# One exponential for both heads' score tiles, and the residual add after the layernorm on one engine

**Profile.** The page is one execution under the profiler, slowest core; times in us unless marked ns, Lnnn a source line. Parts: engine busy times, 40 slices in busy tenths (PEclk is TensorE's granted clock), DMA queues, the critical chain, the costliest instruction groups (busy, mean ns, idle before and its releaser), DMA issues.

```text
span 8210.0 us, 86763 instructions; the slowest of 8 cores (8152.6 to 8210.0 us)
## 1 busy us (share of the span) xinstructions
PE 5284.5 (64%) x27392; PEld 2903.5 (35%) x27392; DVE 2758.0 (34%) x4161; ACT 2824.5 (34%) x3259; POOL 511.7 (6%) x644
## 2 busy tenths in 40 slices
PE   5777787487466666654447777764865666666643
PEld 2444544233233333332124445442322333333321
DVE  3333332313333333333333333323133333333333
ACT  3434443311433333333134434433114333333331
POOL 0000000100100000001100000001000000000011
PEclk8777766687666666657657777777886666666576
DMA  3223222111122222111132222221112222111112
GB/s 37 18 18 26 18 18 18 12 12 13 13 11 12 12 14 12 7 10 11 27 58 18 18 25 19 18 18 13 12 13 14 11 12 14 11 11 7 10 11 49
DMA packets 244288, 139.97 MB, mean 17 GB/s; under 512 B 210946, under 2 KB 211074, under 8 KB 243842
## 3 DMA queue, kind: packets, MB, share of 16 engines
q1 hardware_dynamic: 21634, 33.72, 11.8%
q0 software_dynamic: 222208, 100.70, 9.2%
HBM read 117.59 MB, written 16.78 MB: 16 GB/s over the span
## 4 chain that ended last, share of the span: by engine, by line
PE 49%; ACT 14%; DVE 14%; DMA 11%; issue 8%; POOL 2%; DVEq 0%; ACTq 0%; POOLq 0%; SPq 0%
PE ps L114 26%; PE psa L114 13%; PE psb L114 11%; DMA TF<-TF 9%; ACT BCb L114 9%; DVE TF L114 5%; ACT XT L114 4%; POOL X L114 2%; DVE TBF L114 2%; DVE CH L114 2%; DVE XN L114 1%; DVE QST L114 1%; DVE BCb L114 1%; DVE ODD L114 1%; DVE WP L114 1%
## 5 line engine op out<-in xcount | busy, mean ns | idle before, releaser
L114 ACT ACTIVATE BCb<-psa 128x1024 bf16<-128x1024 f32 (+1 forms) x1088 | 1058.3, 973 | 2224.7 <-PE psb L114 2069.8
L114 PE MATMUL ps<-BCb,VST 128*65 128x256 bf16 x6400 | 1238.4, 375 | 346.9 <-DVE BCb L114 324.5
L114 PEld LDWEIGHTS ps<-BCb,VST 128*65 128x65 bf16 x6400 | 985.3, 158 | 595.5 <-issue 431.8
L114 DVE RECIPROCAL TF<-ps 1x512 f32<-1x512 f32 x256 | 858.1, 3352 | 893.7 <-PE ps L114 561.3
L114 ACT ACTIVATE BCb<-psb 128x1024 bf16<-128x1024 f32 (+1 forms) x1088 | 1055.5, 970 | 70.9 <-PE psb L114 53.1
L114 PE MATMUL ps<-XN,WP 128*128 128x512 bf16 x3072 | 865.4, 443 | 41.2 <-DVE CH L114 18.5
L114 PE MATMUL ps<-IDENTB,BA 128*128 128x128 bf16 x1024 | 129.5, 307 | 739.8 <-ACT BA L114 619.5
L114 PE MATMUL psa<-QST,KST 65*128 65x256 bf16 x2048 | 385.0, 322 | 234.7 <-ACT BCb L114 185.2
L114 PE MATMUL psa<-XN,WP 128*128 128x512 bf16 (+1 forms) x1280 | 447.4, 436 | 121.6 <-DVE WP L114 105.7
L114 PEld LDWEIGHTS ps<-XN,WP 128*128 128x128 bf16 x3072 | 337.8, 112 | 507.5 <-issue 311.5
L114 PE MATMUL psb<-QST,KST 65*128 65x256 bf16 x2048 | 398.0, 330 | 103.9 <-ACT BCb L114 84.6
(11 more groups left out here) (119 smaller groups left out, 5481.1 us busy)
## 6 DMA issues: line engine op xcount, KB each, us to landing
TF<-TF SPq DMA_DIRECT2D x256, 128.0 KB, 6.2
out<-X POOLq DMA_DIRECT2D x32, 512.0 KB, 9.3
X<-x POOLq DMA_DIRECT2D x32, 256.0 KB, 14.3
WP<-Wk POOLq DMA_DIRECT2D x32, 256.0 KB, 5.0
QST<-CH POOLq DMA_DIRECT2D x32, 256.0 KB, 2.9
KST<-CH POOLq DMA_DIRECT2D x32, 256.0 KB, 2.9
WP<-Wattn POOLq DMA_DIRECT2D x32, 256.0 KB, 4.8
WP<-Wq POOLq DMA_DIRECT2D x16, 256.0 KB, 4.6
```

The costliest lines, as they stand in the source:

```text
L114: instr = getattr(obj, rec["f"])(*rec["a"], **rec["k"])
```

**Timings so far.**

| what | value |
|---|---|
| time, median of 2 runs | 8139.19 us (8125.57 to 8152.81) |
| profiled execution: time, span of slowest core | 8211.59 us, 8210.0 us |
| TensorE matmul busy | 5284.5 us (64%) |
| VectorE busy | 2758.0 us (34%) |
| ScalarE busy | 2824.5 us (34%) |
| GpSimd busy | 511.7 us (6%) |
| `BCb<-psa` activations | 1088, 1058.3 us busy, mean 973 ns |
| `BCb<-psb` activations | 1088, 1055.5 us busy, mean 970 ns |
| granted TensorE clock, slowest core | 0.697 |
| chain that ended last | TensorE 49%, ScalarE 14%, VectorE 14%, DMA 11%, issue 8% |

**Task.**

```python
# layer 0 attention (the variance terms ride along as a 65th row)
scores = cov(q, k) + q_var * k_var / D
out = softmax(scores) @ v @ Wo
# layer 0 feed-forward: r = sigmoid(xr @ Wr.T); out = r * (relu(xk @ Wk.T)**2 @ Wv.T)
# layer 1 attention, causal, v = x
scores = where(causal, q @ k.T * scale, NEG_INF)
y = softmax(scores) @ v
w = tril(qa @ ka.T);  y2 = w @ (v[1:] - y[:-1])      # second, linear term
out = (y + y2) @ W_proj
# layer 1 feed-forward: clip(x @ sign(W).T * scale + bias, -100, 100)
x = x + layernorm(out)                               # after every block
```

**Change tried.**

`psa` and `psb` become the two halves of one PSUM tensor of four banks. In both softmax attentions the exponential, issued once for each head and group, is issued once for each group: it reads both halves and writes both heads' places in `BC`. The matmuls keep their order. In the step after a block, all 16 adds are done by VectorE.

```diff
-        PSA = Buf(ctx.enter_context(nc.psum_tensor("psa", [128, 1024], F32)), 1024, 512)
-        PSB = Buf(ctx.enter_context(nc.psum_tensor("psb", [128, 1024], F32)), 1024, 512)
+        PSAB = ctx.enter_context(nc.psum_tensor("psab", [128, 2048], F32))
+        PSA = Buf(PSAB[:, 0:1024], 1024, 512)
+        PSB = Buf(PSAB[:, 1024:2048], 1024, 512)
+        PSABv = PSAB[:, 0:2048].rearrange("p (h x) -> p h x", h=2)
...
-                eng, kw = ("g", {"stream": "ga"}) if tt % 2 else ("v", {})
-                b.op(eng, "tensor_add", X.t[:, tt * 1024: tt * 1024 + D],
+                b.op("v", "tensor_add", X.t[:, tt * 1024: tt * 1024 + D],
...
-                            bci0 = hs * TT + grp * 4
-                            b.op("s", "activation",
-                                 BC.t[:, bci0 * NQ: (bci0 + 4) * NQ],
-                                 PSX.t[:, 0:4 * NQ], ACT.Exp,
-                                 r=PSX.res[0:2], w=BC.res[bci0:bci0 + 4])
+                        bci0 = grp * 4
+                        bcv = BC.t[:, 0:2 * TT * NQ].rearrange(
+                            "p (h x) -> p h x", h=2)
+                        b.op("s", "activation",
+                             bcv[:, :, bci0 * NQ: (bci0 + 4) * NQ],
+                             PSABv[:, :, 0:4 * NQ], ACT.Exp,
+                             r=PSA.res[0:2] + PSB.res[0:2],
+                             w=BC.res[bci0:bci0 + 4] + BC.res[TT + bci0:TT + bci0 + 4])
```

More of the change, by code:

```diff
@@ L323, in post_ln @@
                      w=XT.res[xs:xs + 1])
-                eng, kw = ("g", {"stream": "ga"}) if tt % 2 else ("v", {})
-                b.op(eng, "tensor_add", X.t[:, tt * 1024: tt * 1024 + D],
+                b.op("v", "tensor_add", X.t[:, tt * 1024: tt * 1024 + D],
                      X.t[:, tt * 1024: tt * 1024 + D],
                      XT.t[:, xs * 1024: xs * 1024 + D],
-                     r=XT.res[xs:xs + 1] + X.res[tt:tt + 1], w=X.res[tt:tt + 1],
-                     **kw)
+                     r=XT.res[xs:xs + 1] + X.res[tt:tt + 1], w=X.res[tt:tt + 1])
         def proj4(wslot, rhs=None, stop=True):
@@ L754, in attn_pair @@
                                      w=PSX.res[k // 2:k // 2 + 1])
[L755 to L760, removed]
+                        bci0 = grp * 4
+                        bcv = BC.t[:, 0:2 * TT * NQ].rearrange(
+                            "p (h x) -> p h x", h=2)
+                        b.op("s", "activation",
+                             bcv[:, :, bci0 * NQ: (bci0 + rem) * NQ],
+                             PSABv[:, :, 0:rem * NQ], ACT.Exp,
+                             r=PSA.res[0:(rem + 1) // 2] + PSB.res[0:(rem + 1) // 2],
+                             w=BC.res[bci0:bci0 + rem] + BC.res[TT + bci0:TT + bci0 + rem])
+                        for hs in range(2):
                             for k in range(rem):
```

**After the run.** Slower: a run takes 5.0% more time than it did.

| | before | after |
|---|---|---|
| time, median | 8179.44 us (10 runs) | 8559.53 us (11 runs) |
| lowest to highest | 8121.75 to 8243.9 us | 8539.15 to 8655.01 us |
| ratio | 1 | 1.0498, 95% interval 1.0447 to 1.055 |
| span of the profiled slowest core | 8210.0 us | 8653.6 us |
| its mean granted TensorE clock | 0.697 | 0.694 |

The kernel became 5.0% slower. In some executions the cores of one die are granted a lower clock than the others; the ratio in the table leaves these out, and in the experiments every time, also of the kernels before and after, is the median span of the less disturbed die.

What follows compares the result with a forecast made beforehand. ScalarE's exponentials set the first attention's pace; joined, they take turns with TensorE's score matmuls. 8139 + 576 + 120 - 82 = 8753, plus some 30 for the clock: predicted 8780 us, range 8560 to 9000.

Steps and rivals of the forecast that it cites:

- The geometry of a slice: First attention, slice of four groups: 3.4 us a group, value matmuls starting at 11.4 us instead of 7.60, 3.8 later.
- The first attention's +576 us: First attention: 4.5 us lost a slice, taken between 3.8 and nearer 5 at the lower clock, x 128 = +576 us.
- The causal attention's +120 us: Causal attention: short slices hide the loss in the mask multiply's wait; about 7.5 us a pair, x 16 = +120 us.
- The adds' -82 us: After each block's layernorm: all adds on VectorE remove ScalarE's 1.28 us idle per two tiles, saving 82 us.
- The +30 us for a falling clock: Added to the sum: some 30 us for TensorE's clock falling in the longer gaps.
- The way to no slowdown: First attention: idler TensorE granted clock 0.9 for 0.70, matmuls 747 for 960 us, kernel 8207 us; chance within 2% 0.03.

**Why the prediction was right, and where its terms were off.**

**The main cause.** The kernel is 5.0% slower (ratio 1.0498) because the joint exponential covers all four PSUM banks of the score tile. Before, TensorE filled one head's half while ScalarE read the other's; after, each waits for the other to finish the whole tile. The trace shows it: TensorE idles 2.17 us before each group of eight score matmuls, ScalarE 1.33 us before each exponential (2.16 at the lower clock), and the score matmuls' idle time in the first attention went from 338.6 us (234.7 + 103.9) to 902.9 us. Two runs separate this from the instruction itself. With two narrow exponentials per group that wait for and hold the tile jointly, the kernel still took 1.049 of before. With one exponential reading both heads, but only half of the tile, so that the halves alternate, it took 0.986.

Runs with one part of the change after the other divide its cost, 8532.3 - 8111.9 = 420.4 us: with the adds alone on VectorE the kernel took 137 us less than before, the joint exponential in the first attention on top cost 489.9 us, and in the causal attention as well another 67.8.

The Trainium skill has the rule, in "Perfetto Trace Analysis", section Matmuls: independent matmul groups should rotate through different PSUM banks, so that one's evacuation overlaps the next's matmuls. The trace agrees. The same page, section Optimizing Scalar/DVE Operations, says that grouping into larger operations can help "if the engine is saturated", for a fixed cost per operation; here ScalarE was busy for 34% of the span, the wide exponential saved 0.06 us (1.88 for 1.94) and it cost the overlap.

**The geometry of a slice: right.** A slice is 256 queries of a head pair, with four groups of score matmuls; its score phase runs from the first score matmul to the first value matmul. The prediction built that phase from four rows (matmuls 1.2 us, hand-off 0.15, exponential 1.9, hand-off 0.15, together 3.4 us a group) and made it 11.4 us instead of 7.60, at the higher clock. In the trace after, a group took 3.21 us at the higher clock and 4.04 us when its matmuls ran at the lower one, and a slice with two of four groups at the lower clock took 12.12 us. Between the kernel with the adds moved alone and the one with the joint exponential in the first attention on top, the phase grew by 4.70 us a slice on average, next to the 4.5 that the prediction took.

**The first attention's +576 us: too large; it measured +505.5 us in the two traces and +483 us in the stretches of the cleaner pair just named.** The term was too large because 4.5 us a slice was taken as the whole change. It left out the value matmuls behind the score phase, which became faster by 0.98 us a slice: (4.70 - 0.98) x 128 = 476 us. The clock shows why. Windows of a slice before (us, PE busy, PEld, DVE, ACT and POOL busy, then the granted clock, DMA share, GB/s), from late in the score phase into the value matmuls, which start at 410.76:

```profile
406.00:409.00 3.00, 1.79 (x12) 0.93 (x12) 0.00 (x0) 2.91 (x4) 0.00 (x0) 1.00 0.74 27
409.00:410.70 1.70, 1.67 (x8) 0.99 (x9) 0.85 (x3) 1.39 (x2) 0.00 (x0) 0.55 0.00 0
410.76:412.50 1.74, 1.74 (x10) 1.45 (x9) 1.12 (x2) 1.38 (x2) 0.52 (x1) 0.50 0.12 28
412.50:414.50 2.00, 2.00 (x11) 1.67 (x10) 0.00 (x0) 0.00 (x0) 0.00 (x0) 0.50 0.00 0
414.50:416.80 2.30, 2.30 (x16) 2.04 (x15) 0.00 (x0) 0.00 (x0) 0.00 (x0) 0.68 0.00 0
```

and of a slice after, whose value matmuls start at 573.00:

```profile
560.88:565.00 4.12, 1.95 (x18) 1.39 (x15) 3.35 (x1) 1.88 (x1) 0.00 (x0) 1.00 0.00 0
567.30:569.30 2.00, 1.86 (x8) 1.01 (x8) 0.00 (x0) 0.00 (x0) 0.00 (x0) 0.50 0.87 27
571.34:573.00 1.66, 1.66 (x9) 1.20 (x10) 1.57 (x3) 0.00 (x0) 0.55 (x1) 0.50 0.00 0
573.00:575.00 2.00, 2.00 (x11) 1.69 (x10) 1.40 (x2) 1.65 (x1) 0.00 (x0) 0.50 0.08 16
575.00:577.70 2.70, 2.70 (x25) 2.62 (x24) 0.00 (x0) 0.23 (x1) 0.00 (x0) 0.92 0.02 6
```

Both slices are at 1.00 (2.4 GHz) early on and fall to 0.50 (1.2 GHz). Before, the fall comes with the last score group, and the value matmuls pay for it for 4 us. After, it comes a group earlier, and the clock is back 2 us into the value matmuls. Over the 64 slices of the first sequence of the cleaner pair, the mean granted clock went from 0.82 to 0.67 in the score phase and from 0.60 to 0.72 in the value matmuls. This is no gift: in the score phase after, nothing hides a slower matmul, and the third group at the lower clock costs 4.04 - 3.21 = 0.83 us, in 56 of the 64 slices. So what the clock gave back behind the score phase it had taken, nearly, inside it. That the earlier fall comes from the longer idle gaps fits these windows, but no run here isolated it.

**The causal attention's +120 us: twice too large; it measured +60.6 us in the traces.** Its idea, that slices with few groups hide the loss in the wait for the mask multiply, was right. From the end of one slice's value matmuls to the next one's, averaged over the eight head pairs of the first sequence, slices with one or two groups took the same time before and after to 0.1 us (the first slice of a pair, which follows other work, left out). The four with three or four groups took 0.97, 0.09, 1.17 and 1.41 us more, 3.6 us a pair, where the prediction charged 7.5; x 16 that is 58 us. With the causal exponentials put back to one per head its stretches took 34.6 us less a sequence. The 7.5 us a pair was an estimate that no row supported, and it was high.

**The adds' -82 us: too small; the eight stretches after a block lost 126.3 us.** What was foreseen measured about 12 us a stretch, 8 x 12 = 96 us. A pair of tiles took ScalarE 3.65 us before (2.37 of work and 1.28 of waiting for GpSimd's add) and takes 2.29 now (9.16 us for eight tiles), 1.36 less where 1.28 was counted. What was missed lies at each sequence's end. The stretches with the output stores fell by 27.1 and 26.4 us instead of 12. The stores are issued from GpSimd's queue: before, the first was issued at 4093.28 us, when that engine's last add ended, and now they follow the VectorE adds one by one (138.2 us of idle time in that queue, 32 times, ended by an add). Their median time to landing fell from 9.3 to 5.3 us, and the wait of the next sequence's loads for them from 17.01 to 8.46. With the adds moved alone the kernel took 0.983 of before, 137 us less, and the stretch between the sequences took 75.9 us for 107.1, so this gain too is the adds'.

**The +30 us for a falling clock: it did not show.** The mean granted clock over the span fell from 0.697 to 0.694 only. The feed-forwards took 4.9 us more, less than they differ between the cores of the one execution after (1280.0 to 1330.4 us). In the attention the lower clock of the score phase was already part of the 4.5 us a slice.

**The way to no slowdown** asked for a clock of 0.9 in the first attention. It had 0.71 and 0.73 before and 0.69 and 0.70 after, in the two sequences: no higher, but lower.

The sum was 8780 us for a measured 8559.53, at the very edge of the range of 8560 to 9000 (0.5 us under its lower end). The terms were +576, +120, -82 and +30; the traces show +505.5, +60.6, -126.3 and +4.9. Direction and mechanism were right, the size was about half as large again as it should have been: +644 foreseen, +443.6 in the traces. All four terms erred to the same side, so none made good for another.

**What to carry to other kernels.**

Before fusing two reads of a double-buffered tile into one, ask which buffer the producer may fill meanwhile. If none is left, each round costs the sum of both engines' times in place of the longer one (here 3.21 us a group for 1.92, at the higher clock), and the instruction saved (0.06 us here) is small beside it; fusing within one buffer kept the overlap. Then look at the phase behind the one that you slow down, even if its instructions do not change: here its matmuls gained 0.98 us a slice, because the low clock now fell earlier.

**What the runs showed of the hardware that was not expected.**

A residual add of 128x1024 bf16 takes 0.69 us on VectorE alone but 1.63 beside GpSimd's add of the same size. Timeline of the kernel before:

```profile
2067.67 2.12 POOL L114 TENSOR_TENSOR X<-X,XT 128x1024 bf16<-128x1024 bf16 x1 [1.54 <-ACT XT L114]
2068.70 1.63 DVE L114 TENSOR_TENSOR X<-X,XT 128x1024 bf16<-128x1024 bf16 x1 [2.02 <-ACT XT L114]
```

GpSimd's add ends at 2069.79, and VectorE's, begun 1.03 us after it, at 2070.33, 0.54 us later: it looks as if it stood still until GpSimd was all but done. The Trainium skill has the reason, in "SBUF — State Buffer", section Who interferes with whom: a VectorE tensor_tensor with both inputs in SBUF contends with GpSimd's reads, and the port pair that the two share is an exclusive lock. The trace agrees. One engine doing both adds needs 1.38 us; the two together needed 2.66 us from the first start to the last end, so splitting them was a loss in itself.

A ScalarE instruction over four PSUM banks costs no more per column than two over two banks: 1.88 us for 2048 columns, 1.94 for twice 1024.
